# Gates of a linear-attention scan read from PSUM instead of SBUF, with a ring of three key banks instead of four

### Which function is being tuned?

```python
q = (x @ Wq).reshape(Bb, Ll, H, Dh)
k = (x @ Wk).reshape(Bb, Ll, H, Dh)
v = (x @ Wv).reshape(Bb, Ll, H, Dh)
...
def step(state, inp):
    qt, kt, vt, gt = inp
    gate = jnp.exp(gt)
    state = state * gate[..., None] + vt[..., None] * kt[..., None, :]
    out_t = jnp.einsum('bhvk,bhk->bhv', state, qt)
    return (state, out_t)
```

### What was edited?

The gates of a group are copied by a matmul with the identity matrix into one of two new banks, G, and the scan reads its gates there. To make room, query and value share a bank, VQ, whose writes wait for each other's copies, and the ring of keys goes from four banks to three, with AHEAD from 3 to 2. The first value and query projections, and those of later groups, move to other places of TensorE's stream.

```diff
     PAIRS = GROUPS * LD
-    AHEAD = 3
+    AHEAD = 2
...
-        V, Q = m.ps("V"), m.ps("Q")
-        K = [m.ps(f"K{k}") for k in range(4)]
+        VQ = m.ps("VQ")
+        K = [m.ps(f"K{k}") for k in range(3)]
+        G = [m.ps(f"G{k}") for k in range(2)]
...
                 def query(g):
-                    if g:
-                        eng.wait_ge(q_copied, g)
-                    nc.tensor.matmul(Q[:], wq[:], at_group(XN, g), start=True, stop=True).then_inc(q_done, 1)
+                    if g == 2:
+                        eng.wait_ge(q_copied, 2)
+                    elif g:
+                        eng.wait_ge(v_copied, max(g - 1, 1))
+                    nc.tensor.matmul(VQ[:], wq[:], at_group(XN, g), start=True, stop=True).then_inc(q_done, 1)
 
                 def value(g):
-                    if g:
+                    if g == 0:
+                        eng.wait_ge(q_copied, 1)
+                    elif g + 1 < GROUPS:
+                        eng.wait_ge(q_copied, g + 2)
+                    else:
                         eng.wait_ge(v_copied, g)
-                    nc.tensor.matmul(V[:], wv[:], at_group(XN, g), start=True, stop=True).then_inc(v_done, 1)
+                    nc.tensor.matmul(VQ[:], wv[:], at_group(XN, g), start=True, stop=True).then_inc(v_done, 1)
+
+                def gate(g):
+                    if g >= 2:
+                        eng.wait_ge(st_done, (g - 1) * LD)
+                    nc.tensor.matmul(G[g % 2][:], eye[:], at_group(GT, g), start=True, stop=True).then_inc(g_done, 1)
 
                 def key(j):
                     g, k = divmod(j, LD)
-                    if j >= 4:
-                        eng.wait_ge(kv_done, j - 3)
-                    nc.tensor.matmul(K[j % 4][:], wk[:, k * P:(k + 1) * P], at_group(XN, g), start=True, stop=True).then_inc(k_done, 1)
+                    if j >= 3:
+                        eng.wait_ge(kv_done, j - 2)
+                    nc.tensor.matmul(K[j % 3][:], wk[:, k * P:(k + 1) * P], at_group(XN, g), start=True, stop=True).then_inc(k_done, 1)
...
                 query(0)
+                gate(0)
                 value(0)
-                query(1)
                 for j in range(AHEAD):
                     key(j)
+                query(1)
                 for j in range(PAIRS):
                     g, k = divmod(j, LD)
                     if j + AHEAD < PAIRS:
                         key(j + AHEAD)
-                    if k == 2 and g + 2 < GROUPS:
+                    if k == 1 and g + 2 < GROUPS:
                         query(g + 2)
                     if k == 3 and g + 1 < GROUPS:
+                        gate(g + 1)
+                    if k == 5 and g + 1 < GROUPS:
                         value(g + 1)
                     sum_keys(j)
...
                 def scan(j):
...
+                    if k == 0:
+                        eng.wait_ge(g_done, g + 1)
...
-                    nc.vector.tensor_tensor_scan(st[:, g % 2, k], at_group(GT, g), kv[:, j % 3], before, ALU.mult, ALU.add).then_inc(st_done, 1)
+                    nc.vector.tensor_tensor_scan(st[:, g % 2, k], G[g % 2][:], kv[:, j % 3], before, ALU.mult, ALU.add).then_inc(st_done, 1)
```

More of the change, by code:

```diff
@@ L1897, in gla_states @@
         v_copied, q_copied, o_copied = (m.sem(n) for n in "v_copied q_copied o_copied".split())
+        g_done = m.sem("g_done")
         kv_done, st_done, y_done = (m.sem(n) for n in "kv_done st_done y_done".split())
@@ L1946, in copy_query @@
                         eng.wait_ge(q_stored[g % 2], g // 2 * 16)
-                    nc.scalar.activation(q_sb[:, g % 2], Q[:], ACT.Copy).then_inc(q_copied, 1)
+                    nc.scalar.activation(q_sb[:, g % 2], VQ[:], ACT.Copy).then_inc(q_copied, 1)
                 def copy_value(g):
@@ L1952, in copy_value @@
                         eng.wait_ge(kv_done, (g - 1) * LD)
-                    nc.scalar.activation(v_sb[:, g % 2], V[:], ACT.Copy).then_inc(v_copied, 1)
+                    nc.scalar.activation(v_sb[:, g % 2], VQ[:], ACT.Copy).then_inc(v_copied, 1)
                 copy_query(0)
@@ L1989, in update @@
                         eng.wait_ge(st_done, j - 2)
-                    nc.vector.tensor_tensor(kv[:, j % 3], K[j % 4][:], v_sb[:, g % 2], ALU.mult).then_inc(kv_done, 1)
+                    nc.vector.tensor_tensor(kv[:, j % 3], K[j % 3][:], v_sb[:, g % 2], ALU.mult).then_inc(kv_done, 1)
                 def scan(j):
```

### What does the profiler show before the change?

The page is one execution under the profiler, slowest core; times in us unless marked ns, Lnnn a source line. Parts: engine busy times, 40 slices in busy tenths (PEclk is TensorE's granted clock), DMA queues, the critical chain, the costliest instruction groups (busy, mean ns, idle before and its releaser), DMA issues. The chain is left out here.

```text
span 5772.8 us, 89210 instructions
## 1 busy us (share of the span) xinstructions
PE 4402.2 (76%) x27539; PEld 2945.1 (51%) x27539; DVE 2998.7 (52%) x6037; ACT 2154.4 (37%) x3351; POOL 1976.4 (34%) x1862
## 2 busy tenths in 40 slices
PE   5999999999999986568888888799952221662685
PEld 2888888888888883322222222466620011552222
DVE  4555555555555555647776776211156660222682
ACT  4443444444344433345555555233332210221314
POOL 1766666666666640230000000000023317445140
PEclk7999999999999998779999999699975555996797
DMA  1000000000000000120000000000000001663120
GB/s 43 1 1 1 1 1 1 1 1 1 1 1 1 1 1 6 54 56 21 18 21 20 19 21 23 15 1 0 0 3 0 0 15 38 189 186 83 57 80 18
DMA packets 153526, 144.91 MB, mean 25 GB/s; under 512 B 27496, under 2 KB 128912, under 8 KB 152784
## 3 DMA queue, kind: packets, MB, share of 16 engines
q1 hardware_dynamic: 141168, 123.11, 7.4%
q0 software_dynamic: 8192, 12.63, 1.2%
q10 hardware_dynamic: 3936, 5.79, 0.3%
HBM read 115.65 MB, written 25.79 MB: 25 GB/s over the span
## 5 line engine op out<-in xcount | busy, mean ns | idle before, releaser
L1478 DVE TENSOR_REDUCE l1h_mx<-l1h_first 128x1 f32<-128x512 f32 x1024 | 662.6, 687 | 185.5 <-PE l1h_first L1394 183.9
L1468 ACT ACTIVATE l1h_pt<-l1h_second 128x1024 f32<-128x1024 f32 x512 | 522.8, 1023 | 411.9 <-PE l1h_second L1426 410.1
L780 POOL TENSOR_TENSOR l0s_Al<-l0s_An,l0e_level 128x512 f32<-128x512 f32 x448 | 576.2, 1303 | 172.3 <-DVE l0s_An L666 122.3
L683 DVE TENSOR_TENSOR l0s_W<-l0s_B,net_eye 128x512 f32<-128x512 f32 x384 | 262.3, 689 | 619.8 <-PE l0s_B L426 619.8
L1394 PE MATMUL l1h_first<-l1h_ks,l1h_qs 72*128 72x512 bf16 x1024 | 389.7, 403 | 42.6 <-DMA l1h_ks<-attn_k 30.9
L426 PEld LDWEIGHTS l0s_B<-l0s_U,l0s_Al 128*128 128x128 f32 x3072 | 372.4, 192 | 80.5 <-issue 80.5
L605 ACT ACTIVATE l0s_U<-l0s_C 128x512 f32<-128x512 f32 x384 | 229.3, 597 | 485.8 <-PE l0s_C L426 485.8
L426 PE MATMUL l0s_B<-l0s_U,l0s_Al 128*128 128x128 f32 x3072 | 374.1, 275 | 0.8 <-DVE l0s_U L683 0.8
L1380 POOL COPY l1h_vs<-l_Vh 128x72 f32 (+1 forms) x64 | 15.5, 242 | 1044.8 <-PE l1h_O L1415 1044.7
L426 PE MATMUL l0s_C<-l0s_W,l0s_T 128*128 128x128 f32 x2560 | 347.6, 279 | 28.0 <-DVE l0s_W L683 23.4
L1415 PE MATMUL l1h_O<-l1h_pt,l1h_vs 128*32 128x256 f32 x4096 | 357.4, 419 | 4.9 <-ACT l1h_pt L1468 4.2
(11 more groups left out here) (544 smaller groups left out, 8596.3 us busy)
## 6 DMA issues: line engine op xcount, KB each, us to landing
l2e_w<-in_sparse_w SPq DMA_DIRECT2D x256, 128.0 KB, 2.2
l2e_wo<-in_sparse_wo SPq DMA_DIRECT2D x128, 128.0 KB, 2.7
l3s_qr<-gla_q SPq DMA_DIRECT2D x64, 256.0 KB, 4.7
l1h_qs<-attn_q SPq DMA_DIRECT2D x192, 48.0 KB
l1h_ks<-attn_k SPq DMA_DIRECT2D x192, 48.0 KB
sparse_y<-l2e_y SPq DMA_DIRECT2D x128, 64.0 KB, 2.0
attn_k<-l1p_part SPq DMA_DIRECT2D x40, 128.0 KB, 2.3
attn_ctx<-l1h_out SPq DMA_DIRECT2D x256, 9.0 KB
```

Source lines behind the costliest of these rows:

```text
L683: nc.vector.tensor_tensor(dst[:, hs[j], :], bank(B[j]), over_heads(masks["eye"][:], 4), ALU.add).then_inc(*dve_main.does(f"w{l}{j}"))
L780: nc.gpsimd.tensor_tensor(Al[l % 2][:, hs[j], :], An[s][:, hs[j], :], over_heads(masks["level"][:, l * P:(l + 1) * P], 4), ALU.mult).then_ ...
L1468: nc.scalar.activation(pt[:, t % 2].rearrange("p (a b) -> p a b", a=2), second[t % 2][:], ACT.Exp, scale=float(AD) ** -0.5).then_inc(*b_ac ...
L1478: nc.vector.tensor_reduce(mx[:, u // 2, u % 2:u % 2 + 1], first[u % BANKS][:], AX, ALU.max).then_inc(*a_dve.does(f"m{u}"))
```

### How fast was the old version?

| What | us |
|---|---|
| median of 3 runs | 5776.83 |
| lowest and highest run | 5773.63, 5781.22 |
| the profiled execution's own time | 5774.65 |
| its span in the profile | 5772.8 |
| first key matmul to the start of the last product in the stage | 5431.0 to 5595.3 |

### What happened to the run time?

The edit hardly moved the run time (+0.22%).

| What | before, us | after, us |
|---|---|---|
| median, 22 runs each | 5777.92 | 5791.07 |
| lowest and highest | 5773.63, 5785.02 | 5785.52, 5796.63 |
| the profiled execution's own time | 5774.65 | 5787.65 |
| its span in the profile | 5772.8 | 5785.8 |

The kernel became slower: the ratio is 1.0022, 95% interval 1.0015 to 1.0028, or 13.15 us between the medians.

The account below looks back on a forecast made before the run. With one step less lookahead, a ring closing every two pairs was to set the pace at 2.6 us a pair; 12 us lost over 64 pairs plus 3 to 4 us at the start gave 5793 us, between 5778 and 5806 us.

Parts of the forecast that it names:

- the ring of two pairs: Gated states' stage: scan, GpSimd's product, sum, key's matmuls, update and next scan take 5.2 us, 2.6 us a pair.
- the freed scan: VectorE's scan beside GpSimd's product, 1.92 us; freeing it may allow about 1.75 us a pair, but it is short either way.
- the gate copies would fill TensorE's wait: In the gated states' stage, TensorE's copies of the gates mostly fill time it would wait anyway.
- the steady part: The 64 pairs of a group and a key in the gated states' stage: 0.19 us lost each, 12 us.
- the start: Stage's start: query(1) behind the gate copy and two keys, its store ahead of q's first spread; 3 to 4 us more.
- the sum of 16 us: Whole kernel: 12 us lost in the 64 pairs plus 3 to 4 us at the start, giving 5793 us.
- The way to the other side: Ring shorter than read, TensorE's issue the limit: 0.38 us times 64 saved, 5753 us; faster by over 0.2%: 0.07.

### Why was the prediction right?

The main cause of the 13 us is the step of lookahead that went with the fourth bank of keys. With that number alone changed from 3 to 2 in the old kernel it took 5786.0 us against 5773.7 us, 1.0022 times as long, which is the ratio of the whole change; with it put back to 3 alone in the new kernel it took 5751.9 us, 0.9963 times as long as the old one.

- **That the ring of two pairs would set the pace, at 2.6 us a pair against 2.42.** This was right. The ring runs from a scan over GpSimd's product of it, the sum of that product on TensorE, the key that stands behind this sum in TensorE's stream, and VectorE's update with that key, to the scan after next. In the trace after, the key's matmuls start 0.97 us after the sum's, and the whole ring takes 5.30 us for two pairs, where 5.2 was worked out. VectorE waits 0.79 us a pair for its key, in each of 53 pairs looked at, where it had gone without a gap before.
- **That the freed scan would bring nothing.** This was right for the 64 pairs, though not behind them, as said below. The scan fell from 1.92 to about 1.24 us, and the wait took more than that back. Part of the reason is an accident of order: in the new rhythm GpSimd's product falls into VectorE's wait, so the scan is short from either memory. In the old kernel with two keys of lookahead it took 1.21 to 1.27 us by the median, with gates in SBUF. With three keys of lookahead the place of the gates does count: the new kernel took 5751.9 us with them in PSUM and 5777.9 us with them in SBUF.
- **That the gate copies would fill TensorE's wait.** The runs agree: the old kernel with less lookahead and no copies took 2.63 us a pair, the new one with copies 2.62.
- **That the steady part would lose 12 us and the start 3 to 4 us.** It was 14.2 and 2.6 us. The start is late because the second query projection now stands behind the gate copy and two keys: the copy of its result began at 5431.58 us before and at 5433.94 us after. The first spread of q waits in both kernels behind the store of that result.
- **What the sum of 16 us left out** is 3.8 us that came back behind the stage, and they came from the gates in PSUM. Before, VectorE's last scan began 0.16 us ahead of GpSimd's product of the scan before it, and that product took 2.15 us. TensorE waited 2.19 us, and its last sums and the stage behind began at half clock. After, the product took no more than 1.27 us, TensorE waited 1.58 us and kept its clock. The new rhythm is not the cause: in both kernels tried with the gates in SBUF, the old one with two keys of lookahead and the new one with three, this product took 2.15 us again and TensorE waited 2.49 and 2.18 us. From the last product to the first addition behind the stage they needed 19.9 and 20.6 us, against 20.8 us before and 17.0 us after. With the gates in PSUM and three keys it was 17.0 us too. These are the last product and sums in the timelines, of the kernel before and of the kernel after, and then two windows, of which the granted clock (PEclk) is to be read, in the same order:

```profile
5592.99 1.25 DVE L2000 TENSOR_TENSOR_SCAN l3s_st<-l_GT,l3s_st,l3s_kv 128x512 f32<-128x512 f32 x1
5593.15 3.38 POOL L2016 TENSOR_TENSOR l3s_y<-l3s_st,l3s_qr 128x512 f32<-128x512 f32 x2 [1.16 <-DVE l3s_st L2000]
5595.35 3.78 PE L1925 MATMUL l3s_out<-l3s_y,net_eye 128*128 128x512 f32 x4 [2.19 <-POOL l3s_y L2016]
```

```profile
5611.00 2.48 POOL L2034 TENSOR_TENSOR l3s_y<-l3s_st,l3s_qr 128x512 f32<-128x512 f32 x2 [1.45 <-DVE l3s_st L2018]
5612.31 2.35 PE L1938 MATMUL l3s_out<-l3s_y,net_eye 128*128 128x512 f32 x4 [1.58 <-POOL l3s_y L2034]
```

```profile
core 0: us, PE busy (x) PEld busy (x) DVE busy (x) ACT busy (x) POOL busy (x), PEclk, DMA share, GB/s
...
5595.00:5605.00 10.00, 8.71 (x10) 3.31 (x11) 0.75 (x2) 2.51 (x3) 1.52 (x2) 0.51 0.00 0
```

```profile
core 0: us, PE busy (x) PEld busy (x) DVE busy (x) ACT busy (x) POOL busy (x), PEclk, DMA share, GB/s
...
5612.00:5622.00 10.00, 7.64 (x16) 2.72 (x16) 1.52 (x4) 4.91 (x7) 1.48 (x2) 1.00 0.00 0
```

The four matmuls of the last two sums took 2.35 us after and 3.78 us before. That the shorter idle time is what kept the clock fits all five traces, but no run changed that idle time alone.

- **That 5793 us came within 2 us of the measured 5791 us** is in part luck: the steady part lost 2 us more than the sum had it, the start 1 us less, and the 3.8 us behind the stage were not in it.
- **The way to the other side, 5753 us by TensorE's own issue of 2.04 us a pair,** did not come in this kernel. The 2.04 us are 4.75 matmuls of 0.43 us: two for the key, two for the sum, and an eighth of the six for query, value and gates. With the lookahead put back that limit was reached: the new kernel took 2.10 us a pair, with TensorE waiting only 3.2 us in 100. Its saving was put at 0.38 us a pair and measured 0.30. That the time of 5751.9 us lies so near 5753 is in part luck, as the kernel before took 4 us less beside it than in the first comparison.

The Trainium skill, Perfetto Trace Analysis, section "Optimization Strategy", says that the same gap repeated on the engine that should be busy can mean too few buffers. VectorE's repeated 0.79 us gap looks like that, and a bank had indeed been taken away. But with the lookahead put back and still three banks VectorE waited for keys 7.7 us in a window of 100 us, against 29.8 us in the same window of the kernel after, and the kernel took 0.9963 times the old one's time, so the order of TensorE's stream was at fault and not the number of banks.

### What carries over to other kernels?

Where an engine takes its work in order, write down which instruction waits for which far-off result, and divide the length of that ring by the number of steps it spans; do it again whenever a buffer, and the lookahead with it, is given up. Fewer buffers don't always ask for less lookahead: here three banks carried three keys ahead, and in 100 us TensorE's matmuls waited only for products (3.2 us) and never for a bank, because a bank is free again as soon as its update has run. And a faster instruction on the engine that had been the bottleneck is proof of nothing until one sees whether the idle time before it grew.

### What did the runs show of the hardware?

A scan of 512 columns with gates and inputs in SBUF took 1.92 us when GpSimd's product from SBUF had begun 0.42 us earlier, and 1.21 to 1.28 us when it had not; with the gates in PSUM it took 1.21 us when it began 0.53 us into a product. In the timeline before, the product ends 0.85 us after the scan's start and the scan 1.07 us after that, as if the scan had stood still for most of the time until the product was done. The Trainium skill, SBUF — State Buffer, section "Who interferes with whom", says that a VectorE instruction with two inputs in SBUF contends with a GpSimd instruction that reads SBUF, that one with at most one such input doesn't, and that the one which issues second blocks. The traces agree on all three: 1.92 us against 1.21, and at the end of the stage before, where the scan was first by 0.16 us, the product took 2.15 us instead of 1.27 and the scan 1.25 us.

TensorE's granted clock was 0.51, its level of 1.2 GHz, in the 10 us in which the old kernel ended its last sum; idle times of 1.30 and 2.19 us had gone before. In the new kernel, where one of 0.61 and one of 1.58 us had gone before, it was 1.00. In the new kernel with three keys of lookahead and the gates in SBUF it was 0.55 in the 10 us that hold the last sums, behind idle times of 1.30 and 2.18 us.
